# Two sparse expert stages: up weights stationary on TensorE, and half of a combine moved to GpSimd

**Profiler page.** How to read it: one execution, slowest core, us unless ns; L and a number is a source line. 1 busy time by engine, 2 the same in 40 slices (tenths; PEclk the granted TensorE clock), 3 DMA queues, 4 the chain that set the end, 5 groups by cost and what they waited for, 6 DMA issues and landing times.

```text
span 816.0 us, 18832 instructions
## 1 busy us (share of the span) xinstructions
PE 638.5 (78%) x5626; PEld 503.9 (62%) x5629; DVE 562.6 (69%) x2180; ACT 381.8 (47%) x996; POOL 293.5 (36%) x337
## 2 busy tenths in 40 slices
PE   0872756868999996898844989976989575999990
PEld 0750225747899995576633868854766464888870
DVE  4888986877877778487886546758878861555661
ACT  0665855843344442575611544534656233444440
POOL 3702650000000000555525675563465161674443
PEclk9995766975999999699975999975999755999996
DMA  5127015000000000000002323431000053222322
GB/s 157 26 45 313 1 24 149 2 8 8 13 20 19 19 13 0 2 3 3 2 13 65 81 82 80 123 101 35 3 2 3 5 156 93 76 80 61 112 66 88
DMA packets 50515, 43.87 MB, mean 54 GB/s; under 512 B 12832, under 2 KB 44606, under 8 KB 49918
## 3 DMA queue, kind: packets, MB, share of 16 engines
q1 hardware_dynamic: 45436, 32.34, 14.3%
q0 software_dynamic: 4992, 10.46, 3.8%
HBM read 24.91 MB, written 17.86 MB: 52 GB/s over the span
## 4 chain that ended last, share of the span: by engine, by line
PE 59%; DVE 16%; issue 6%; POOL 4%; ACT 4%; DMA 3%; SPq 1%; POOLq 0%; DVEq 0%; ACTq 0%
PE ps L1668 12%; PE ps L1134 7%; PE ps L1678 6%; PE ps L736 4%; PE ps L1688 3%; PE ps L746 2%; PE ps L759 2%; PE ps L784 2%; POOL expert_rows L1751 2%; PE ps L1153 2%; PE ps L1151 2%; PE ps L1152 2%; PE ps L752 2%; PE ps L789 2%; PE ps L1650 2%
## 5 line engine op out<-in xcount | busy, mean ns | idle before, releaser
L1764 POOL DMA_INDIRECT expert_results<-space,b_to x92 | 87.9, 956 | 93.1 <-DVE b_to L1529 58.5
L1668 PE MATMUL ps<-w_block,space 128*128 x368 | 117.2, 442 | 0.0
L599 POOL TENSOR_SCALAR xn<-x,moments,rstd 128x128 f32<-128x128 f32 x32 | 25.6, 800 | 214.0 <-DVE rstd L590 211.9
L1291 DVE SCALAR_TENSOR_TENSOR x<-ps,ew,x 128x128 f32<-128x128 f32 x272 | 76.4, 344 | 28.2 <-PE ps L1134 25.1
L1533 DVE TENSOR_TENSOR space<-sg,ps 128x256 f32<-128x256 f32 (+1 forms) x92 | 43.4, 471 | 66.3 <-ACT sg L1604 66.3
L1751 POOL DMA_INDIRECT expert_rows<-sent,slot x64 | 61.8, 965 | 65.5 <-DVE slot L1501 47.3
L1134 PE MATMUL ps<-w_dn,space 128*128 128x128 f32 x544 | 73.9, 285 | 4.3 <-DVE space L1307 4.2
L1134 PEld LDWEIGHTS ps<-w_dn,space 128*128 128x128 f32 x544 | 70.0, 195 | 9.9 <-DVE space L1307 5.1
L1668 PEld LDWEIGHTS ps<-w_block,space 128*128 128x128 f32 x368 | 64.7, 196 | 17.7 <-issue 1.3
L1678 PEld LDWEIGHTS ps<-w_block,space 128*128 128x128 f32 (+1 forms) x460 | 65.5, 191 | 15.0 <-issue 3.4
L1678 PE MATMUL ps<-w_block,space 128*128 (+1 forms) x460 | 66.6, 276 | 2.5 <-ACT space L1610 2.5
(11 more groups left out here) (288 smaller groups left out, 1556.9 us busy)
## 6 DMA issues: line engine op xcount, KB each, us to landing
expert_rows<-w_block SPq DMA_DIRECT2D x4, 1552.5 KB, 10.3
space<-expert_rows SPq DMA_DIRECT2D x92, 67.5 KB, 1.9
x_split<-expert_results SPq DMA_DIRECT2D x16, 256.0 KB, 3.8
w_block<-in_L_ffn_w_dram SPq DMA_DIRECT2D x2, 1024.0 KB, 6.9
space<-in_L_ffn_w_dram SPq DMA_DIRECT2D x32, 64.0 KB, 1.9
space<-in_L_ffn_W_dram SPq DMA_DIRECT2D x32, 64.0 KB
expert_results<-space,b_to POOLq DMA_INDIRECT x92
space<-in_L_ffn_W_dram SPq DMA_DIRECT2D x8, 176.0 KB
```

The costliest lines, as they stand in the source:

```text
L1291: last = dve.scalar_tensor_tensor(x[:, t, :], ps[:, BANK_Y[g % 2], P * j:P * j + P], ew[:, t, bass.ds(n.n, 1)], x[:, t, :], ALU.mult, ALU.add)
L1668: last = pe.matmul(ps[:, bank[s % 2], 0:W], b_xT[:, s % 2, :], w_up[:, bass.ds(expert[s], 1), W * k:W * k + W].rearrange("p a n -> p (a n) ...
L1764: pool.indirect_dma_start(B.results[b // HBLOCKS], to, b_y[:, b % 4, :], None).then_inc(y_stored[b % 4], 16)
```

**Starting point.**

| what | engine | number |
|---|---|---|
| whole span | PE / DVE / ACT / POOL | 638.5 / 562.6 / 381.8 / 293.5 us busy |
| granted TensorE clock, mean | PE | 0.857 |
| blocks of layer 2, about 447 to 545 us | PE / ACT | 90.21 / 44.74 us busy of 98 |
| blocks of layer 3, about 688 to 795 us | PE / ACT | 106.17 / 51.78 us busy of 107 |
| one block of layer 2 around 500 us, L1668 start to L1668 start | PE | 502.19 - 500.34 = 1.85 us |
| one block of layer 3 around 740 us, the same | PE | 743.95 - 741.66 = 2.29 us |
| number of a block's expert read into a register, L1656 x92 | PE's sequencer | 302 ns, and 151 ns for the arithmetic on it; begun 0.5 to 0.6 us apart |
| copy of 128x512 out of PSUM, L644 / of 128x128, L1599 | ACT | 586 / 270 ns |
| silu of 128x256 / 128x352, L1604 | ACT | 380 / 460 ns |
| a run of 16 down matmul passes in layer 1, L1134, 128 columns each | PE | 2.02 us |
| add of one 128x128 tile, L397 | POOL | 454 ns |
| one tile step of the last attention, steady | PE | 579.15 - 574.77 = 4.38 us |

**Reference program.**

```python
x = x + tanh(g_xattn[2]) * attention(layernorm(x), ctx)      # 16 heads
# layer 2: H = 256; the two chosen logits go through a softmax
y = (silu(xt @ w1[e]) * (xt @ w3[e])) @ w2[e]                # for the 2 chosen e of each token
x = x + tanh(g_ffn[2]) * sum over the 2 of prob * y
x = x + tanh(g_xattn[3]) * attention(layernorm(x), ctx)      # 16 heads, with biases
# layer 3: H = 352; the two chosen scores are the weights
y = (silu(xt @ W1[e].T) * (xt @ W2[e].T)) @ W3[e].T
x = x + tanh(g_ffn[3]) * sum over the 2 of score * y
```

**Patch.** In both expert layers ScalarE reads the number of the block's expert into a register and copies that expert's up weights (512 or 704 columns) into one of two buffers, `b_w`; TensorE uses pieces of up to 128 columns of it as the stationary operand and the turned rows as the moving one, so the hidden values come out turned already. The turning of the product on TensorE, and ScalarE's copy of it, are gone. In layer 3 (pieces of 128, 128 and 96) silu and product become two instructions each. In the last attention GpSimd adds the second half's results, two tiles at each of tile steps 4 to 7, and computes their roots four tiles at a time; VectorE keeps their statistics, two tiles a step.

```diff
-                    pool.wait_ge(roots_ready, 1 if A.L == 2 else 2 if i.t < HALF else 3)
+                    pool.wait_ge(roots_ready, A.L - 1)
...
+                if A.L == 3 and (i := at(4)) is not None:
+                    if i.t < 4:
+                        add_late(pool, BLOCK[2], i.t)
+                    if i.t in (3, 5):
+                        quad_roots(pool, (i.t + 1) // 2, (i.t + 3) // 2)
...
-                if A.L == 3 and (i := at(0)) is not None and i.t == 3:
-
-                    combine(dve, BLOCK[2], (2, 3))
-                    for t in range(HALF, TILES):
+                if A.L == 3 and (i := at(5)) is not None and i.t < 4:
+
+                    dve.wait_ge(combined_pool, i.t + 1)
+                    for t in range(HALF + 2 * i.t, HALF + 2 * i.t + 2):
                         ins = dve.bn_stats(stats[:, 0, t, :], x[:, t, :])
-                    linked_ln(dve, ins)
-                    norm_roots(dve, 0, done=(roots_ready, 3), tiles=range(HALF, TILES))
+                    if i.t % 2:
+                        linked_ln(dve, ins)
+                        aggregate(dve, 2 + i.t // 2)
...
                     if s >= 2:
-                        dve.wait_ge(b_hid_turned, B.base + s - 1)
-                    dve.tensor_tensor(b_h[:, s % 2, 0:W], sg[:, s % 2, 0:W], ps[:, BANK_BU[s % 2], 0:W], ALU.mult).then_inc(b_hid, 1)
+                        dve.wait_ge(b_down, B.base + s - 1)
+                    for size, some in B.spans:
+                        ins = dve.tensor_tensor(b_hT[0:size, s % 2, some], sg[0:size, s % 2, some], ps[0:size, BANK_BU[s % 2], some], ALU.mult)
+                    ins.then_inc(b_hid, 1)
...
+        def add_late(pool, B, j):
+
+            pool.wait_ge(y_loaded[2 + j // 2], 32 * (B.n + 1))
+            for k, done in enumerate((added_pool, combined_pool)):
+                for t in range(HALF + 2 * j, HALF + 2 * j + 2):
+                    ins = pool.tensor_tensor(x[:, t, :], x[:, t, :], y_rows[:, k, t, :], ALU.add)
+                ins.then_inc(done, 1)
+                pool.wait_ge(done, j + 1)
...
-            for s in range(-1, BLOCKS + 1):
+            if B.layer == 2:
+                act.wait_ge(w2_loaded, 64)
+            else:
+                act.wait_ge(w3_copied, EXPERTS)
+            for s in range(-1, BLOCKS):
                 if s + 1 < BLOCKS:
-                    act.wait_ge(b_turned, B.base + s + 2)
                     if s >= 1:
                         act.wait_ge(b_up, B.base + s)
+                    if (s + 1) % HBLOCKS == 0:
+                        act.wait_ge(owners_ready, 2 * B.n + (s + 1) // HBLOCKS + 1)
+                    expert = act.value_load(owner[0:1, s + 1:s + 2], min_val=0, max_val=EXPERTS - 1)
+                    act.copy(b_w[:, (s + 1) % 2, 0:2 * W], w_up[:, bass.ds(expert, 1), 0:2 * W].rearrange("p a n -> p (a n)"))
+                    act.wait_ge(b_turned, B.base + s + 2)
                     act.copy(b_xT[:, (s + 1) % 2, :], ps[:, BANK_X, 0:P]).then_inc(b_copied, 1)
-                if 0 <= s < BLOCKS:
+                if s >= 0:
                     act.wait_ge(b_up, B.base + s + 1)
                     if s >= 2:
                         act.wait_ge(b_hid, B.base + s - 1)
-                    act.activation(sg[:, s % 2, 0:W], ps[:, BANK_BG[s % 2], 0:W], ACT.Silu).then_inc(b_silu, 1)
-                if s >= 1:
-                    b = s - 1
-                    act.wait_ge(b_hid_turned, B.base + b + 1)
-                    if b >= 2:
-                        act.wait_ge(b_down, B.base + b - 1)
-                    act.copy(b_hT[:, b % 2, 0:nc_, :], ps[:, BANK_H, 0:P * nc_].rearrange("p (c q) -> p c q", q=P)).then_inc(b_hid_copied, 1)
+                    for size, some in B.spans:
+                        ins = act.activation(sg[0:size, s % 2, some], ps[0:size, BANK_BG[s % 2], some], ACT.Silu)
+                    ins.then_inc(b_silu, 1)
...
                     for k, bank in enumerate((BANK_BG, BANK_BU)):
-                        last = pe.matmul(ps[:, bank[s % 2], 0:W], b_xT[:, s % 2, :],
-                                         w_up[:, bass.ds(expert[s], 1), W * k:W * k + W].rearrange("p a n -> p (a n)"),
-                                         start=True, stop=True)
+                        for c, (off, size) in enumerate(B.pieces):
+                            last = pe.matmul(ps[0:size, bank[s % 2], P * c:P * c + P],
+                                             b_w[:, s % 2, W * k + off:W * k + off + size],
+                                             b_xT[:, s % 2, :], start=True, stop=True)
                     last.then_inc(b_up, 1)
...
-                if 1 <= s <= BLOCKS:
-                    b = s - 1
-                    pe.wait_ge(b_hid, B.base + b + 1)
-                    if b >= 1:
-                        pe.wait_ge(b_hid_copied, B.base + b)
-                    for c, (off, size) in enumerate(B.pieces):
-                        last = pe.transpose(ps[0:size, BANK_H, P * c:P * c + P], b_h[:, b % 2, off:off + size], ident)
-                    last.then_inc(b_hid_turned, 1)
```

More of the change, by code:

```diff
@@ L208, in build @@
         w_down = w_block[:, EXPERTS * 704:].rearrange("p (e c n) -> p e c n", e=EXPERTS, c=3)
-        b_h = space[:, 0:704].rearrange("p (r c) -> p r c", r=2)
-        b_hT = space[:, 704:1472].rearrange("p (r c q) -> p r c q", r=2, c=3)
+        b_hT = space[:, 704:1472].rearrange("p (r n) -> p r n", r=2)
+        b_w = space[:, 3072:4480].rearrange("p (r n) -> p r n", r=2)
         b_xT = space[:, 1472:1728].rearrange("p (r q) -> p r q", r=2)
@@ L293, in build @@
         b_turned, b_copied, b_up = sem("b_turned"), sem("b_copied"), sem("b_up")
-        b_silu, b_hid, b_hid_turned, b_hid_copied = sem("b_silu"), sem("b_hid"), sem("b_hid_turned"), sem("b_hid_copied")
+        b_silu, b_hid = sem("b_silu"), sem("b_hid")
         b_down, y_copied = sem("b_down"), sem("y_copied")
@@ L402, in body @@
                                        head_mask.unsqueeze(1).unsqueeze(3).broadcast_to([P, 2, 4, LEN]), ALU.mult).then_inc(k_spread, 1)
+                if A.L == 3 and (i := at(4)) is not None:
[3 more added lines that the diff above has]
+                        quad_roots(pool, (i.t + 1) // 2, (i.t + 3) // 2)
                 step = route_step(at)
                 if step in (1, 5):
-                    quad_roots(pool, BLOCK[A.L], step // 4)
+                    quad_roots(pool, step // 4, 4 * BLOCK[A.L].n + step // 4 + 1)
                 if step in (1, 2, 5, 6):
@@ L1346, in __init__ @@
                 self.layer, self.wide, self.pieces = layer, wide, pieces
+                self.spans = [(128, slice(0, 256))] + [(size, slice(P * c, P * c + P)) for c, (off, size) in enumerate(pieces) if c == 2]
                 self.n = layer - 2
@@ L1355, in build @@
         BLOCK = {2: Blocks(2, 256, [(0, 128), (128, 128)]), 3: Blocks(3, 352, [(0, 128), (128, 128), (256, 96)])}
-        BANK_X, BANK_BG, BANK_BU, BANK_H, BANK_BY = 0, (1, 3), (2, 4), 5, (6, 7)
+        BANK_X, BANK_BG, BANK_BU, BANK_BY = 0, (1, 3), (2, 4), (6, 7)
         BANK_W = ((0, 1, 5), (2, 3, 6))
@@ L1373, in aggregate_quad, with aggregate @@
             dve.wait_ge(x_stats, 16 * B.layer + 4 * q + 4)
+            aggregate(dve, q)
+        def aggregate(dve, q):
             for t in range(4 * q, 4 * q + 4):
@@ L1376, in aggregate_quad, with quad_roots @@
             ins.then_inc(quad_aggregated, 1)
-        def quad_roots(pool, B, q):
+        def quad_roots(pool, q, count):
             some = slice(4 * q, 4 * q + 4)
             pool.wait_ge(half_cleared, 1)
-            pool.wait_ge(quad_aggregated, 2 * B.n + q + 1)
+            pool.wait_ge(quad_aggregated, count)
             pool.tensor_scalar(quad_var[:, :], moments[:, 0, some, 1], EPS, None, ALU.add).then_inc(quad_var_ready, 1)
-            pool.wait_ge(quad_var_ready, 2 * B.n + q + 1)
+            pool.wait_ge(quad_var_ready, count)
             pool.tensor_tensor(rstd[:, 0, some], quad_var[:, :], minus_half[:, :], ALU.pow).then_inc(quad_rooted, 1)
-            pool.wait_ge(quad_rooted, 2 * B.n + q + 1)
+            pool.wait_ge(quad_rooted, count)
         def norm_pair(eng, B, p):
@@ L1509, in blocks_vector @@
         def blocks_vector(dve, B):
-            W = B.wide
             dve.wait_ge(x_stats, 16 * (B.layer + 1))
@@ L1545, in blocks_vector @@
                     else:
-                        dve.wait_ge(added, 6 * B.n + j + 1)
+                        dve.wait_ge(added, 4 * B.n + j + 1)
                     for t in range(2 * j, 2 * j + 2):
@@ L1565, in combine @@
                 add_results(dve, g, 0).then_inc(added, 1)
-                dve.wait_ge(added, 6 * B.n + 4 + g - 1)
+                dve.wait_ge(added, 9)
                 add_results(dve, g, 1).then_inc(combined, 1)
-                dve.wait_ge(combined, 6 * B.n + 4 + g - 1)
+                dve.wait_ge(combined, 9)
+        def add_late(pool, B, j):
[5 more added lines that the diff above has]
```

(15 more changed lines are left out.)

**Forecast.** The prediction took TensorE to bound the steady blocks, with ScalarE becoming its rival after the change; 5 us in layer 2, 2 in layer 3 and 6 in the attention made 13 us less, 801 us, range 785 to 815.

**Effect.** The edit saved 2.7% of the run time.

The kernel after takes 792.12 us (median of 4 runs, 790.91 to 793.12) against 813.84 us of the kernel before (4 runs): ratio 0.9733, 95% interval 0.9699 to 0.9767, 21.7 us less. The profiled execution of after took 790.91 us, its span is 788.7 us.

The account below looks back on a forecast made before the run.

Parts of the forecast that it names:

- the two block terms: Expert blocks: 34 free blocks of layer 2 at 0.15 us less, 5 us, and 46 of layer 3 at 0.05 less, 2 us.
- TensorE's pass count: Steady blocks: at 0.11 us a pass, TensorE needs about 2.12 us in layer 3 and 1.5 in layer 2.
- ScalarE as the bound: Expert blocks: with the register read half hidden, ScalarE's step is 1.65 to 1.75 us in layer 2, 2.1 to 2.3 in layer 3.
- What the step of layer 2 held beside its passes: Layer 2's blocks: TensorE needs 1.5 us with 13 passes, against 1.85 before.
- The early blocks of layer 2: First dozen blocks of layer 2: they go at GpSimd's pace, 2.52 us for a pair of indirect DMAs; 34 blocks are free.
- The attention: Start of the last attention: 9.8 us leave the chain, less about 1 for scores and 3 for statistics: 6 us.
- 3 us for the statistics: Last attention: deduction from the 9.8 us because statistics still load a nearly full VectorE.
- The way it could have been slower: Expert blocks: register read not hidden at all on ScalarE, 10 + 7 us more, less 6 in the attention: 825 us.

**Why the prediction was right in direction and range, and where its sizes failed.**

The forecast was 801 us (785 to 815), 13 us less than before; measured were 792.12 us, 21.7 us less. Direction and range held. The sum was too small in all three of its terms: 5 us for the blocks of layer 2 (measured, by stages, 9.2), 2 us for those of layer 3 (9.6) and 6 us for the attention (8.2). The stages are those of the two profiled executions, which differ by 5 us more than the medians. That the time lay in the range does not bear out the two block terms: they rested on a pace of ScalarE that the runs do not show.

**The main cause.** In the steady blocks TensorE is the bound before and after, and the change takes passes from it. With the up weights stationary the product comes out turned, so the turns fall away: 0.22 us a block in layer 2 and 0.33 us in layer 3. When as many turns, of a constant and with nobody waiting for them, were put back into the kernel after, its steps rose from 1.45 to 1.67 and from 2.11 to 2.44 us and the kernel took 808.03 us instead of 792.12. Its ratio to the kernel before went from 0.9733 to 0.9912, so the turns carry about two thirds of the gain. The shorter pieces of the up product give a part back, 0.14 us a block in layer 3 (1.33 against 1.19 us) and 0.02 in layer 2 (0.89 against 0.87). In layer 2 the step lost another 0.2 us, the cost of register work on TensorE's sequencer, told below. The late combine gave the rest: VectorE no longer adds in layer 2's late results and takes their roots at the start of the last attention, where 9.8 us of the chain of waits had been VectorE's. The block part of the change alone, with the attention as before, took 797.29 us against 815.77 us of the kernel before timed beside it, a ratio of 0.9787; the attention part alone took 807.57 us, a ratio of 0.9906.

**TensorE's pass count: right.** The forecast took 0.11 us for a pass of 128 columns and came to 2.12 us in layer 3 and 1.5 us in layer 2; the chain of waits shows 2.11 and 1.45. The weights of each pass are loaded behind the pass ahead, even in a run of 19. The Trainium skill, in "TensorE: Matmul & The Clock Gate", section "LDWEIGHTS (loading the stationary operand)", puts a load at its columns / 1.2 in ns; by that an estimate for 128 columns is 107 ns, just under the measured spacing of 111 ns, and the trace agrees in that no gap opens. It records each load as 192 ns, overlapping its neighbours, which is longer than that estimate.

**ScalarE as the bound: wrong, and it cost most of the missing gain.** The forecast held that ScalarE, with a register read of 0.8 us half exposed, would need 1.65 to 1.75 us a block in layer 2 and 2.1 to 2.3 in layer 3, and so granted the blocks 0.15 and 0.05 us a step. They got 0.40 and 0.18, and the block part alone was worth 18.5 us where 7 had been forecast. ScalarE's timeline in one block of layer 3 of the kernel after, and then what its sequencer did (duration in ns, minimum, median and maximum, and start in us):

```profile
743.68 0.54 ACT L1634 ACTIVATE sg<-ps 128x256 f32<-128x256 f32 x2 [0.54 <-PE ps L1694]
744.32 0.78 ACT L1626 COPY space<-w_block 128x704 f32 x1
745.00 0.26 ACT L1628 COPY space<-ps 128x128 f32<-128x128 f32 x1
745.79 0.38 ACT L1634 ACTIVATE sg<-ps 128x256 f32<-128x256 f32 x1 [0.53 <-PE ps L1694]
```

```profile
L1625 ACTq TENSOR_LOAD <-owner x1: 287/287/287, 743.7 to 743.7; - x1
L1625 ACTq FUSED_REGOPS  x1: 152/152/152, 744.0 to 744.0; - x1
```

The read starts with the silus and the copy follows 0.62 us later, in nearly every block, not 0.8. Of that 0.1 us stands open behind the silus (744.32 - 743.68 - 0.54), and behind the shorter silu of layer 2 it is 0.25 us, where 0.4 had been taken as exposed. The two copies overlap by 0.1 us (745.10 - 745.00). From the start of the silus to the end of the last copy ScalarE takes 745.26 - 743.68 = 1.58 us, not 2.1 to 2.3, and then waits 0.53 us for TensorE. Besides the read, the work itself was priced 0.2 us too high there: 1.7 us against 0.54 for the silus and 0.94 for the copies. In layer 2 the work (1.26 us) was priced right, and its round there, the work of one block with what stands open of the read and less the overlap, comes to about 1.41 us, not 1.65 to 1.75: just under TensorE's 1.45. With copy and read both left out, the weights taken at fixed addresses, the kernel took 792.48 us with the same steps, so neither set the time; but in layer 2 only 0.03 to 0.04 us was left.

**What the step of layer 2 held beside its passes: overlooked.** The forecast set 1.5 against 1.85 us and did not ask why 1.85 was more than the passes of before, 0.87 + 0.45 + 0.22 + 0.11 = 1.65. That the new step would be the bare sum of its passes was assumed without a reason, and came true. TensorE's sequencer reads the number of the block's expert (302 + 151 ns and what lies between, 0.6 to 0.7 us from begin to end) and works out addresses, and the 0.2 us were that. With the read and the arithmetic left out of the kernel before, its step in layer 2 was 1.64 us and it took 808.22 us against 816.35 timed beside it; with only the arithmetic of the up weights left out, 1.75 us and 812.16 us. In layer 3, whose passes are longer, the step stayed at 2.29 us both times. The Trainium skill, in "Perfetto Trace Analysis", section "Sequencer Loop", says that the sequencer pushes engine instructions into a queue and carries out control instructions itself; the trace agrees: during a read from 501.1 to 501.8 us the passes follow one another without a gap, and after it the first up pass, due 0.11 us behind the turn that starts at 501.96, starts at 502.19, and the second another 0.10 us late. That TensorE's queue of passes had run empty by then is the likely way; no row shows the queue itself. The kernel after still makes this read for the down weights and has no gap, even with the turns back (1.67 us). It no longer waits for ScalarE's copy of the turned product just ahead of it, and its up weights need no arithmetic; which of the two matters how much was not taken apart beyond the half that the arithmetic alone gave.

**The early blocks of layer 2: right in kind, too few counted.** The forecast counted the first dozen out, since GpSimd's two indirect DMAs take 2.52 us a block there. The first 12 steps took 24.81 us before and 24.49 after. But the stretch at GpSimd's pace begins only after some steps and ends about 17 steps after layer 2's first result (37.7 us before, 35.9 after), so 28 steps were free and not 34. These 28 went from 49.2 to 41.8 us, 7.4 us less and not 28 x 0.40 = 11. The rest went to a wait behind a store of results that took 5.49 us while the results of the first half were read back, and to VectorE, which with two adds on top of its step set a pace of 1.54 us. Layer 3 gained 9.6 us, near 42 x 0.18 = 7.6 and 2.2 in its last three steps. One step of 3.46 us, behind a store that took 3.28 us, cost it little, as steps around it were shorter.

**The attention: right in kind, and a little too small with 6 us.** The 9.8 us of VectorE's adds, statistics and roots left the chain. From layer 2's last result to layer 3's first it took 8.2 us less in the kernel after, 7.2 us less with the attention part alone, which was worth 816 x 0.0094 = 7.7 us in time. The forecast took off 3 us for the statistics on a nearly full VectorE, and that was the term too large. Five tile steps that hold them went from 556.79 to 579.67 us, by the starts of the reciprocal, 22.9 us against 5 x 4.38 = 21.9 for steady steps of the kernel before: 1 us.

**The way it could have been slower** (the read wholly exposed on ScalarE, 825 us) did not occur, for the read ran beside the silu and only 0.25 us (layer 2) and 0.1 us (layer 3) of it stood open.

**What to carry to other kernels.**

Where TensorE is the bound, count its passes and compare the sum with the step: here 0.11 us a pass gave the new step to the hundredth, and the 0.2 us by which the old step stood over its sum was a second gain waiting. An operand swap that yields the product turned is worth the turns less what the shorter pieces add (0.33 - 0.14 us in layer 3, where 352 columns became three passes' worth of 128), and a copy that it needs costs nothing while its engine's round stays below TensorE's: by 0.5 us in layer 3 here, but by no more than 0.04 us in layer 2, where a somewhat longer copy would have set the step (an inference, not run). A register read cost only what stuck out behind work already under way: 0.1 and 0.25 us behind ScalarE's silus, 0.2 us with its arithmetic in TensorE's short step and nothing in its long one.

**What the runs showed of the hardware.**

- Float32 passes of 128, 256 and 352 moving columns took 0.111, 0.217 and 0.297 us in steady runs at a granted clock of 1.00, the 2.4 GHz level: 0.84 to 0.87 ns a column, with the loading of 128 stationary columns hidden in every one, though each load is recorded as 192 ns.
- A register read of 0.6 to 0.7 us on TensorE's sequencer, with the address arithmetic that uses it, opened a gap of 0.2 us in a step of 1.85 us and none in one of 2.29 us.
- A store of results that lands in about 2.2 us at other times (771.68 to 773.91 us) took 5.49 us in the stretch in which four reads of 256 KB each had just been issued.
